# Graph layer on one core: transposed-half copies on VectorE and a unit later, degree roots inside the last units, own bank for the last tile, row loads in four transfers, idle products ahead of the first unit

**Profile.** How to read it: one execution, slowest core, us unless ns; L and a number is a source line. 1 busy time by engine, 2 the same in 40 slices (tenths; PEclk the granted TensorE clock), 3 DMA queues, 4 the chain that set the end, 5 groups by cost and what they waited for, 6 DMA issues and landing times.

```text
span 1883.2 us, 44861 instructions
## 1 busy us (share of the span) xinstructions
PE 1833.1 (97%) x19584; PEld 1453.0 (77%) x19584; DVE 1247.8 (66%) x1546; ACT 1279.8 (68%) x1209; POOL 1271.7 (68%) x793
## 2 busy tenths in 40 slices
PE   4999999999999999999999999999998999999999
PEld 3777777777777777777777777777777888888888
DVE  7988788789987777778777877787776211111111
ACT  5989988889898889988988898899886000000000
POOL 5889889889999999999999999999872000000000
PEclk9999999999999999999999999999999999999999
DMA  9976777768977788888767788888336644545520
GB/s 153 184 91 91 113 113 92 101 90 100 126 102 102 95 100 108 100 103 106 102 91 102 94 99 107 100 102 107 108 115 248 233 161 167 202 170 177 204 101 12
DMA packets 190409, 229.39 MB, mean 122 GB/s; under 512 B 7940, under 2 KB 163588, under 8 KB 186116
## 3 DMA queue, kind: packets, MB, share of 16 engines
q0 software_dynamic: 135168, 67.13, 45.6%
q1 hardware_dynamic: 29380, 145.77, 21.3%
q10 hardware_dynamic: 25664, 13.63, 2.6%
HBM read 352.32 MB, written 75.50 MB: 227 GB/s over the span
## 4 chain that ended last, share of the span: by engine, by line
PE 87%; POOL 5%; DVE 3%; issue 2%; ACT 2%; DMA 0%; SPq 0%; DVEq 0%; POOLq 0%; ACTq 0%
PE cos_ps L837 31%; PE cos_ps L917 12%; PE top_ps L917 12%; PE top_ps L883 11%; PE top_ps L887 11%; PE top_ps L885 11%; POOL ustage L331 5%; DVE xe L709 1%; POOL arena L310 1%; ACT xe L434 1%; DVE uT_lo L621 0%; PE cos_ps L894 0%; DMA asb<-x_in 0%; ACT asb L373 0%; ACT uT_hi L418 0%
## 5 line engine op out<-in xcount | busy, mean ns | idle before, releaser
L331 POOL TENSOR_TENSOR ustage<-xe,ustage 128x1024 f16<-128x1024 f32 x512 | 1096.7, 2146 | 139.4 <-ACT xe L434 131.8
L709 DVE TENSOR_TENSOR xe<-cos_ps,arena 128x1024 f32<-128x1024 f32 x512 | 626.6, 1224 | 236.0 <-PE cos_ps L837 144.5
L430 ACT ACTIVATE ustage<-xe,ebias,ab 128x1024 f16<-128x1024 f32 x512 | 635.2, 1241 | 141.9 <-DVE xe L709 140.5
L883 PE MATMUL top_ps<-h,ustage 128*128 128x129 f16 x4096 | 720.7, 220 | 5.9 <-POOL ustage L331 3.7
L887 PE MATMUL top_ps<-h,ustage 128*128 128x129 f16 x4096 | 720.4, 220 | 0.0
L885 PE MATMUL top_ps<-hlo,ustage 128*128 128x128 f16 x4096 | 719.9, 219 | 0.0
L434 ACT ACTIVATE xe<-xe,ebias,ab 128x1024 f32<-128x1024 f32 x512 | 628.6, 1228 | 0.7 <-POOL ustage L331 0.6
L883 PEld LDWEIGHTS top_ps<-h,ustage 128*128 128x128 f16 x4096 | 401.4, 98 | 66.1 <-POOL ustage L331 10.1
L885 PEld LDWEIGHTS top_ps<-hlo,ustage 128*128 128x128 f16 x4096 | 401.5, 98 | 57.0 <-issue 0.5
L887 PEld LDWEIGHTS top_ps<-h,ustage 128*128 128x128 f16 x4096 | 401.4, 98 | 0.0
L837 PE MATMUL cos_ps<-uT_hi 128*128 128x512 f16 x1024 | 306.3, 381 | 15.3 <-DVE uT_lo L621 14.0
(11 more groups left out here) (114 smaller groups left out, 1040.9 us busy)
## 6 DMA issues: line engine op xcount, KB each, us to landing
arena<-adj_in_dram POOLq DMA_DIRECT2D x256, 256.0 KB, 8.0
at_scratch<-arena SPq DMA_DIRECT2D x128, 512.0 KB, 5.1
arena<-at_scratch SPq DMA_DIRECT2D x26, 2048.0 KB, 8.8
xe<-at_scratch SPq DMA_DIRECT2D x6, 2048.0 KB, 8.8
h_scratch<-asb SPq DMA_DIRECT2D x16, 256.0 KB, 9.6
arena<-h_scratch SPq DMA_DIRECT2D x16, 256.0 KB, 6.3
ustage<-h_scratch ACTq DMA_DIRECT2D x8, 512.0 KB, 4.1
ptmp<-x_in ACTq DMA_DIRECT2D x8, 512.0 KB, 5.4
```

Of the source, the lines that this page charges most:

```text
L331: nc.gpsimd.tensor_tensor(elo[:, n % ES, :], ef[:, n % XS, :], ehi[:, n % ES, :], ALU.subtract).then_inc(elo_done, 1)
L430: nc.scalar.activation(ehi[:, n % ES, :], xm[:, n % XS, :], ACT.Exp, bias=ebias[:, 0:1], scale=ab[:, 1:2]).then_inc(ehi_done, 1)
L709: nc.vector.tensor_tensor(xm[:, n % XS, :], cos_ps[:, slot_of(n), :], at8[:, m % W, :, n % B], ALU.mult).then_inc(x_done, 1)
L883: nc.tensor.matmul(top_ps[:, bank, col:col + P + 1], head, h1[:, s, 0:P + 1], start=(first and t % 3 == 0), stop=final, skip_group_check=True)
```

**Starting point.**

| what | value |
|---|---|
| time, median of 3 runs | 1884.93 us (1883.39 to 1885.18) |
| the profiled execution: its time, its span | 1885.31 us, 1883.2 us |
| TensorE busy | 1833.1 us, 97% |
| VectorE, ScalarE, GpSimd busy | 1247.8, 1279.8, 1271.7 us (66%, 68%, 68%) |
| TensorE busy in 400 to 800 us | 397.77 of 400 us, in 4498 matmuls (30 a unit) |
| TensorE busy in 800 to 1400 us | 600.00 of 600 us |
| TensorE busy in 100 to 400 us | 289.47 of 300 us |
| TensorE busy in 1400 to 1450 us | 45.27 of 50 us |
| granted clock in 30 to 45 us, then in 45 to 100 us | 0.77, 1.00 |
| chain that ended last | TensorE 87%, GpSimd 5%, VectorE 3% |

**Task.**

```python
h = jnp.maximum(_layernorm(x, axis=-1), 0.0)          # x: 8192 x 128 f32
deg = jnp.clip(adj.sum(axis=1), 1.0)                  # adj: 8192 x 8192 f32 of zeros and ones
dis = deg ** (-0.5)
diffusion = (dis[:, None] * adj * dis[None, :]) @ h - h
norms = jnp.maximum(jnp.linalg.norm(h, axis=-1), 1e-8)
sim = h @ h.T / (norms[:, None] * norms[None, :])
attn = softmax(beta * sim * adj, axis=1)
out = x + diffusion + sigmoid(alpha) * (attn @ h - h)
```

**Modification.** The six transposes (`AHEAD`) move one unit later, and VectorE copies both halves, so that ScalarE has no part in them. The degrees are formed two units earlier, and the three refining steps of the root run on VectorE in the last three units instead of behind them. The last tile of the last panel is summed in a bank of its own in the other buffer, is finished apart, and the last store holds two tiles instead of four. Each chunk of rows is loaded in four transfers of twice the size, issued at every second unit, instead of eight. Twenty-four products of the identity are added between the first transposes and the first cosines. Some statistics steps move by some units.

```diff
-    AHEAD = {22: 2, 30: 3, 66: 4, 78: 5, 98: 6, 106: 7}
+    AHEAD = {23: 2, 31: 3, 67: 4, 79: 5, 99: 6, 107: 7}
+    DONE = [[((0, 1), False), ((2, 3), True), ((4, 5), False), ((6, 7), True)],
+            [((0, 1), False), ((2, 3), True), ((4, 5), True), ((6,), False), ((7,), True)]]
+    STORES = [[(0, 4), (4, 8)], [(0, 4), (4, 6), (6, 8)]]
+        def tile_sums(panel, t):
+            return acc2[0][:, 0, :] if (panel, t) == (PANELS - 1, PT - 1) else acc2[panel % 2][:, t, :]
...
             def load_rows(k, part):
                 panel, ch = ORDER[k]
-                q, half = part // 2, part % 2
-                of = slice(16 * half, 16 * (half + 1))
-                pool.dma_start(rows8[k % RS][C * q:C * (q + 1), of, :],
-                               adj_v[panel][:, of, 2048 * ch + 512 * q:2048 * ch + 512 * (q + 1)]).then_inc(rows_loaded[k % RS], 16)
+                q = part
+                pool.dma_start(rows8[k % RS][C * q:C * (q + 1), :, :],
+                               adj_v[panel][:, :, 2048 * ch + 512 * q:2048 * ch + 512 * (q + 1)]).then_inc(rows_loaded[k % RS], 16)
...
-                    part = n - first_unit(k)
-                    if 0 <= part < 8:
+                    part, odd = divmod(n - first_unit(k), 2)
+                    if 0 <= part < Q and not odd:
...
-            def copy_head(hb, slot):
-                act.wait_ge(uT_done, hb + 1)
-                nc.scalar.activation(uT_hi[:, PW * hb:PW * (hb + 1)], cos_ps[:, slot, :], ACT.Copy).then_inc(uT_hi_copied, 1)
...
-                if n in AHEAD:
-                    copy_head(AHEAD[n], (slot_of(n) + 1) % 2)
...
-                if n == UNITS - 2:
+                if n == UNITS - 4:
                     act.wait_ge(deg_in_place, Q)
                     rough_root(dis2[:, :], degs[:, :]).then_inc(deg_root, 1)
...
             def copy_uT(hb, slot):
                 dve.wait_ge(uT_done, hb + 1)
                 of = slice(PW * hb, PW * (hb + 1))
-                if hb < READY:
-                    link(nc.vector.tensor_copy(uT_hi[:, of], cos_ps[:, slot, :]))
-                else:
-                    dve.wait_ge(uT_hi_copied, hb - READY + 1)
+                link(nc.vector.tensor_copy(uT_hi[:, of], cos_ps[:, slot, :]))
                 nc.vector.tensor_tensor(uT_lo[:, of], cos_ps[:, slot, :], uT_hi[:, of], ALU.subtract).then_inc(uT_copied, 1)
...
+            def late_dis(step):
+                if step == 0:
+                    dve.wait_ge(deg_root, 1)
+                    dve.wait_ge(deg_in_place, Q)
+                late_step(degs[:, :], dis2[:, :], small[:, :], dis2[:, :], step, dis_ready if step == 2 else None)
...
-                if n == UNITS - 6:
+                if n == UNITS - 8:
                     clip_deg()
-                if n == UNITS - 3:
+                if n == UNITS - 5:
                     move_deg()
-            dve.wait_ge(deg_root, 1)
-            refine_root(degs[:, :], dis2[:, :], small[:, :], dis2[:, :]).then_inc(dis_ready, 1)
+                if n >= UNITS - 3:
+                    late_dis(n - (UNITS - 3))
...
-                for bank in range(PT // 2):
-                    two = (2 * bank, 2 * bank + 1)
-                    dve.wait_ge(tiles_done, PT // 2 * panel + bank + 1)
+                for tiles, store in DONE[panel == PANELS - 1]:
+                    done += 1
+                    dve.wait_ge(tiles_done, done)
                     for part in range(2):
-                        for t in two:
+                        for t in tiles:
...
-                    if bank % 2:
-                        nc.vector.memset(gate_tmp[:, 1:2], 0.0).then_inc(out_ready, 1)
+                    if store:
+                        last.then_inc(out_ready, 1)
...
-                if n == UNITS - 9:
-                    degrees()
-                if n == UNITS - 7:
+                if n == UNITS - 11:
+                    degrees()
+                if n == UNITS - 9:
                     degrees_to_tiles()
...
             transposed(0, 0)
             transposed(1, 1)
+            for k in range(WARM):
+                nc.tensor.matmul(top_ps[:, 0, 0:P], ident32[:, :], ident32[:, :], start=True, stop=True)
             for n in range(UNITS + LAG):
```

More of the change, by code:

```diff
@@ L194, in gnn_block_kernel @@
         uT_done = sem("uT_done")
-        uT_hi_copied = sem("uT_hi_copied")
         uT_copied = sem("uT_copied")
@@ L248, in _ @@
                 load_x(g, 1)
-            sp.wait_ge(rows_loaded[0], 16 * 8)
+            sp.wait_ge(rows_loaded[0], 16 * Q)
             for g in range(2, CH):
@@ L307, in load_rows @@
                 panel, ch = ORDER[k]
-                q, half = part // 2, part % 2
-                of = slice(16 * half, 16 * (half + 1))
-                pool.dma_start(rows8[k % RS][C * q:C * (q + 1), of, :],
-                               adj_v[panel][:, of, 2048 * ch + 512 * q:2048 * ch + 512 * (q + 1)]).then_inc(rows_loaded[k % RS], 16)
+                q = part
+                pool.dma_start(rows8[k % RS][C * q:C * (q + 1), :, :],
+                               adj_v[panel][:, :, 2048 * ch + 512 * q:2048 * ch + 512 * (q + 1)]).then_inc(rows_loaded[k % RS], 16)
             pool.wait_ge(x_loaded[0], 16 * Q)
             for k in range(RS):
-                for part in range(8):
+                for part in range(Q):
                     load_rows(k, part)
@@ L335, in first_unit @@
                 return max(16 * (k - RS) + 13, SUM_UNITS[8 * (k - RS) + 7] + 1)
-            tails = {7: 4, 9: 5, 11: 6, 13: 7, 44: 8, 47: 9, 54: 10, 57: 11, 70: 12, 73: 13, 80: 14, 83: 15}
+            tails = {7: 4, 9: 5, 11: 6, 13: 7, 44: 8, 47: 9, 59: 10, 62: 11, 70: 12, 73: 13, 80: 14, 83: 15}
             for n in range(UNITS):
@@ L435, in _ @@
                                      scale=ab[:, 1:2]).then_inc(ef_done, 1)
-                if n in (3, 5, 38, 51, 64, 76):
-                    head_of_h({3: 2, 5: 3, 38: 4, 51: 5, 64: 6, 76: 7}[n])
+                if n in (3, 5, 38, 56, 64, 76):
+                    head_of_h({3: 2, 5: 3, 38: 4, 56: 5, 64: 6, 76: 7}[n])
                 elif n in (7, 55, 87):
@@ L472, in _ @@
             for panel in range(PANELS):
[L473 to L476, removed]
+                for part, (t0, t1) in enumerate(STORES[panel == PANELS - 1]):
+                    act.wait_ge(out_ready, 2 * panel + part + 1)
+                    act.dma_start(out_v[panel][:, t0:t1, :], o2[:, panel % 2, t0:t1, :]).then_inc(out_stored[panel % 2], 16)
                 if panel + 2 < PANELS:
@@ L480, in _ @@
             for s in range(2):
-                act.wait_ge(out_stored[s], 16 * 2 * (PANELS // 2))
+                act.wait_ge(out_stored[s], 16 * (2 * (PANELS // 2) + s))
         @block.vector
@@ L562, in early_norms, with late_step @@
                 refine_root(ssq[:, of], vb[:, of], vc[:, of], rnorm[:, of]).then_inc(rnorm_ready, 1)
-            def late_step(value, root, tmp, to, step):
+            def late_step(value, root, tmp, to, step, done=None):
                 near = late_ps[:, 0:value.shape[-1]]
@@ L570, in late_step @@
                 link(nc.vector.tensor_tensor(tmp, tmp, near, ALU.mult))
-                link(nc.vector.scalar_tensor_tensor(out=near if step < 2 else to, in0=tmp, scalar=1.5, in1=near,
-                                                    op0=ALU.add, op1=ALU.mult))
+                last = nc.vector.scalar_tensor_tensor(out=near if step < 2 else to, in0=tmp, scalar=1.5, in1=near,
+                                                      op0=ALU.add, op1=ALU.mult)
+                if done is None:
+                    link(last)
+                else:
+                    last.then_inc(done, 1)
+                    dve.wait_ge(done, 1)
             def late_var(g):
@@ L639, in turn @@
                 if w == 0:
-                    dve.wait_ge(rows_loaded[k % RS], 16 * 8 * (k // RS + 1))
+                    dve.wait_ge(rows_loaded[k % RS], 16 * Q * (k // RS + 1))
                 if m >= W:
@@ L713, in _ @@
             XSTATS = {6: (2, 0, 4), 7: (2, 4, 9), 8: (2, 9, 10), 9: (2, 10, 11), 11: (2, 11, 12), 12: (2, 12, 13), 13: (2, 13, 14),
-                      14: (2, 14, 16), 24: (3, 0, 1), 25: (3, 1, 2), 27: (3, 2, 3), 28: (3, 3, 4), 29: (3, 4, 5), 31: (3, 5, 6),
+                      14: (2, 14, 16), 24: (3, 0, 1), 25: (3, 1, 2), 27: (3, 2, 3), 28: (3, 3, 4), 29: (3, 4, 5), 30: (3, 5, 6),
                       32: (3, 6, 7), 33: (3, 7, 8), 34: (3, 8, 13), 35: (3, 13, 14), 36: (3, 14, 15), 37: (3, 15, 16)}
@@ L740, in _ @@
                     late_scale(2 if n < 30 else 3, (n - 19) % 22)
-                elif n in (23, 45):
-                    late_shift(2 if n == 23 else 3)
+                elif n in (22, 45):
+                    late_shift(2 if n == 22 else 3)
                 elif n in (6, 54, 86):
@@ L751, in _ @@
                     late_unit_rows({18: 2, 26: 3, 62: 4, 70: 5, 94: 6, 102: 7}[n])
-                elif n == 130:
+                elif n == 186:
```

(27 more changed lines are left out.)

**Forecast.** The prediction took TensorE to bound the kernel, with work for 97% of the span, so only its waits could be won. Terms 7 + 2.8 + 1 + 1 - 1 gave about 11 us: 1874 us, range 1867 to 1882.

**Outcome.** The edit saved 1.1% of the run time.

The kernel after takes 1862.34 us (median of 4, 1862.15 to 1862.88) against 1884.34 us of the kernel before (median of 4, the three runs of the table above and one more): a ratio of 0.9886, with a 95% interval of 0.9871 to 0.9902.

What follows compares the result with a forecast made beforehand.

Steps and rivals of the forecast that it cites:

- the late high half: Six later units: VectorE idle 15.3 us for ScalarE's high half, within TensorE's largest wait, 14.0 us for the low half.
- the largest step: Six later units: with both copies on VectorE, 7 of the 9.9 us of TensorE's waits were taken as saved.
- the only clock that the forecast priced: First cosines, where 30 to 45 us shows a clock of 0.77: a higher clock may give 1 us.
- the size of the six waits: Six later units: waits of 1.65 us each, 9.9 us in all, 7 saved; a copy of about 1.2 us replaces VectorE's idle time.
- the row transfers: GpSimd's row issues: doubled, perhaps 1.3 us each, with longer single delays but the same sum; 1 us lost.
- The mechanism named for a slower end: TensorE waiting behind GpSimd's longer issues: 0.15 us at each of 128, 19 us, time about 1893 us; slower given 0.04.
- the degrees and the end: Second pass's head: roots inside the units remove 2.8 us; end: two fewer additions and a half-size last store, 1 us.
- the idle products at the start: Start: they fit into the 4.1 us wait, and a higher clock for the first cosines may give 1 us.

**Why the forecast was right in direction and half the size.**

The main cause of the 22.0 us is the six units at which TensorE waited for the transposed unit rows: moving both copies to VectorE and the transposes a unit later, alone, took 13.4 us off (1870.88 against 1884.29 us). By the traces that is the 9.9 us of the waits, 3.4 us of lower clock behind two of them and 1.7 us of it behind the last unit, less 2.0 us of new waits behind GpSimd. The forecast was 11 us in all, 1874 us with a range of 1867 to 1882; the time is 1862.34.

- **Sound: that TensorE's waits bound the time, and that the largest was the late high half.** With ScalarE's copy given to VectorE and nothing else changed, 11.7 us went. ScalarE started its copy 1.75 us after the transposes, behind an exponential in its queue; VectorE starts 0.11 us behind them.
- **Failed, the largest step: each wait was priced at its own length.** The forecast took 7 of the 9.9 us of the six waits, and 2.8 us for the one ahead of the second pass. The granted clock, 0.83 in the 10 us around each of two of the six waits and 0.80 and 0.86 behind the last unit, was in the trace of before and went into no term; the only clock that the forecast priced was that of the start. Filling the six waits with idle products, with the copies as late as before, took 1880.77 against 1884.29 us, 3.5 us less (1.7 to 5.1), and kept the clock at 1.00 in both stretches, so the clock's share there is shown by a run. The 1.7 us behind the last unit are read from the traces and shown by no run. Together that is about 5 us.
- **Failed: the size of the six waits.** All 9.9 us vanished, not 7: nothing replaced ScalarE's queue in front of the copies. A small part came back, as TensorE's waits behind GpSimd grew from 3.7 to 5.7 us with this part alone; 1.8 us of it are two waits behind steps of GpSimd that this part moves five units later. With the copies given to VectorE and those steps left in place they stayed at 3.7 us.
- **Failed, with the wrong sign: the row transfers, priced as 1 us lost.** The estimate was 1.3 us for a doubled issue and the same sum on GpSimd. It measures 0.80 us against 0.67 for one of half the size, so the sum falls from 171.7 to 102.8 us. With eight transfers put back the kernel took 1865.95 us, 3.6 us more: GpSimd then needed 2.77 us for a unit with a row issue where TensorE needs 2.65, so it could not make up for a step of 1.1 us (a part of h) that it has in four units between 160 and 220 us, and TensorE waited behind each of them. With four transfers it waited behind one. The mechanism named for a slower end, TensorE behind GpSimd, was the right place, but the change relieved it.
- **About right: the degrees and the end.** The head of the second pass is 3.1 us shorter (2.8 forecast) and the end 1.1 us (1 forecast). With the degrees' part alone the kernel took 1877.89 against 1883.58 us, 5.7 us less, wait and clock together; in that profiled execution the clock also stayed up behind one of the six waits that this part leaves as they are, so the 5.7 us may hold up to 1.7 us of chance.
- **Failed, but small: the idle products at the start.** They do not fit into the 4.1 us wait; they run 5.4 us (32.2 to 37.5 us). Without them the kernel takes 1862.21 us, so they are worth nothing, where 1 us was forecast.

The parts add up to 22.9 us (13.4 for the six units, 3.6 for the rows, 3.1 + 1.7 for the head of the second pass, 1.1 for the end) beside 22.0 measured; the sum counts the 1.7 us of clock behind the last unit twice, since it stayed up in the profiled execution of the six units' part alone as well. How the 13.4 us divide between the copies and the unit is not settled: 1.8 us between the two medians is within their intervals. The 1.1 us at the end were only read from the traces.

**What to carry to other kernels.**

Price a wait of TensorE by its length and by the granted clock in the microseconds behind it, and look at the clock in narrow windows: here two waits of about 2 us cost 3.4 us more. One profiled execution is one draw: behind the same wait the clock fell in one kernel and not in another. A copy that another engine waits for is late by what stands ahead of it in its own engine's queue, so give it to the engine that is idle when its input is ready, even if that engine then does more. Where an engine's work in a unit, issues included, is a few per cent longer than the bottleneck's unit (here 2.77 against 2.65 us), it cannot catch up after a longer step, and the bottleneck may wait; fewer and larger transfers cut the issuing.

**What the runs showed of the hardware.**

- A row transfer of 512 KB costs GpSimd 0.80 us to issue, one of 256 KB 0.67 us: most of it does not go with the size. It lands 10.8 us after the issue, against 8.0. The Trainium skill, "Perfetto Trace Analysis", section "DMA Instruction — SWDGE (GPSIMD)", states that such an instruction ends for the profiler when its descriptors are written and not when the data has moved; these numbers agree.
- In the trace of before the granted clock fell to its lower level behind waits of 2.44 and 1.99 us and not behind those of 1.51, 1.66, 1.14 and 1.14 us. With the degrees' part alone, and six waits of the same length, it fell behind the one of 1.99 us only. Behind the same 2.8 us wait ahead of the second pass it fell in the trace of before and not in that of the six units' part alone. So the length of the wait alone doesn't decide it. The Trainium skill, "TensorE: Matmul & The Clock Gate", section "What's actually happening", calls the throttled level the default one, which activity releases; the run with idle products in the waits agrees, with 1.00 where before had 0.83.
